# Silu of z on ScalarE straight from the PSUM bank, beside the convolution's Silu

**Trace summary.** How to read it: one execution, slowest core, us unless ns; L and a number is a source line. 1 busy time by engine, 2 the same in 40 slices (tenths; PEclk the granted TensorE clock), 3 DMA queues, 4 the chain that set the end, 5 groups by cost and what they waited for, 6 DMA issues and landing times. The chain is left out here.

```text
span 479.8 us, 8852 instructions; the slowest of 8 cores (471.4 to 479.8 us)
## 1 busy us (share of the span) xinstructions
PE 439.1 (92%) x3088; PEld 315.0 (66%) x3088; DVE 325.6 (68%) x673; ACT 248.4 (52%) x602; POOL 217.2 (45%) x253
## 2 busy tenths in 40 slices
PE   5899798699999899996898879999999999999996
PEld 2766566466777566774666658766677767676774
DVE  2696877987778876888586633358666666667433
ACT  2247564259356583671864423226455565555553
POOL 5230525565346645484386845125224444444420
PEclk9699999989999999997999959999999999999998
DMA  7910000000000000000000000031212222222100
GB/s 214 299 42 14 1 1 1 2 0 1 0 2 1 1 0 2 0 2 0 2 1 1 0 2 0 1 122 37 65 35 64 68 68 68 68 67 69 32 2 23
DMA packets 7789, 16.53 MB, mean 34 GB/s; under 512 B 1217, under 2 KB 4162, under 8 KB 7618
## 3 DMA queue, kind: packets, MB, share of 16 engines
q1 hardware_dynamic: 7600, 15.93, 11.0%
q10 hardware_dynamic: 146, 0.03, 0.1%
HBM read 15.70 MB, written 0.26 MB: 33 GB/s over the span
## 5 line engine op out<-in xcount | busy, mean ns | idle before, releaser
L1790 ACT ACTIVATE probs<-psum 128x512 f32<-128x512 f32 (+1 forms) x80 | 44.3, 553 | 47.6 <-PE psum L1653 27.4
L1900 DVE TENSOR_REDUCE part_max<-psum 128x1 f32<-128x512 f32 (+1 forms) x80 | 49.2, 633 | 28.6 <-PE psum L1628 21.4
L513 POOL TENSOR_TENSOR yv<-yv,scan 128x512 f32<-128x512 f32 x16 | 21.4, 1336 | 96.0 <-DVE scan L940 96.0
L1563 POOL TENSOR_TENSOR ex_lo<-ex_raw,ex_hi 128x768 fp32r<-128x768 f32 x22 | 41.1, 1868 | 46.9 <-ACT ex_hi L1762 46.9
L840 DVE SCALAR_TENSOR_TENSOR conv<-pre,small,conv 128x512 f32<-128x512 f32 x60 | 48.9, 871 | 0.3
L102 PE MATMUL psum<-stage 128*128 128x512 f32 (+1 forms) x80 | 36.6, 458 | 4.9 <-DVE stage L816 3.7
L690 ACT ACTIVATE yT<-psum 128x512 f32<-128x512 f32 x16 | 9.5, 595 | 56.1 <-PE psum L1272 56.1
L1262 PEld LDWEIGHTS psum<-scan 128*128 128x128 f32 x256 | 32.8, 201 | 8.2 <-issue 8.2
L1667 PE MATMUL psum<-probs,values 128*32 128x128 f32 (+3 forms) x768 | 35.0, 256 | 0.0
L503 POOL TENSOR_TENSOR scan<-scan,decay 128x512 f32<-128x512 f32 x16 | 24.4, 1524 | 22.5 <-DVE scan L921 22.4
L1580 POOL TENSOR_TENSOR h_lo<-gated,h_hi 128x256 fp32r<-128x256 f32 x22 | 16.2, 735 | 38.2 <-ACT h_hi L1838 38.2
(11 more groups left out here) (284 smaller groups left out, 1243.3 us busy)
## 6 DMA issues: line engine op xcount, KB each, us to landing
ex_raw<-in_experts SPq DMA_DIRECT2D x22, 384.0 KB, 3.3
scan<-in_factors SPq DMA_DIRECT2D x1, 2048.0 KB, 16.3
x<-in_u SPq DMA_DIRECT2D x3, 512.0 KB, 18.7
xc<-in_w_xbc SPq DMA_DIRECT2D x1, 640.0 KB, 9.2
zs<-in_w_zdt SPq DMA_DIRECT2D x1, 520.0 KB, 6.8
x<-in_u SPq DMA_DIRECT2D x2, 256.0 KB, 3.5
wo<-in_w_out SPq DMA_DIRECT2D x1, 512.0 KB, 19.7
k_parts<-in_w_own SPq DMA_DIRECT2D x1, 274.0 KB, 5.7
```

Of the source, the lines that this page charges most:

```text
L1563: nc.gpsimd.tensor_tensor(w_lo[:, e % WRING, :], w_raw[:, e % RAWS, :], w_hi[:, e % WRING, :].bitcast(F32), ALU.subtract).then_inc(w_lo_re ...
L1790: nc.scalar.activation(probs[:, n % PRING, 0:w], psum[:, B_S + n % 2, 0:w], ACT.Exp, scale=float(DH) ** -0.5).then_inc(prob_ready, 1)
L1900: nc.vector.tensor_reduce(part_max[:, p % 2, sp % SPH, first // BANK:first // BANK + 1], psum[:, MAX_BANKS[u], 0:w], AX, ALU.max).then_inc ...
```

**Timings so far.**

| stretch of core 1, us | PE busy | DVE busy | ACT busy | granted TensorE clock |
|---|---|---|---|---|
| 0 to 60 | 49.27 | 39.56 | 26.82 | 0.91 |
| 60 to 93 | 28.50 | 28.18 | 16.37 | 1.00 |
| 93 to 108 | 11.81 | 12.62 | 6.43 | 0.77 |
| 108 to 205 | 92.50 | 76.00 | 59.98 | 1.00 |
| 205 to 232 | 22.46 | 22.37 | 13.18 | 0.87 |
| 232 to 300 | 60.83 | 38.86 | 33.36 | 0.92 |
| 300 to 480 | 173.78 | 108.01 | 92.31 | 0.99 |

**Reference program.**

```python
zxbcdt = u @ W_in.T
z = zxbcdt[..., :D_INNER]
xBC = zxbcdt[..., D_INNER:D_INNER + CONV_DIM]
xBC = conv_b + sum((xp[:, w:w + l, :] * conv_w[:, w] for w in range(D_CONV)))
xBC = jax.nn.silu(xBC)
y = _chunked_ssd(x, dt, A, Bm, Cm)
y = y + x * D[None, None, :, None]
y = y * jax.nn.silu(z)
y = y * jax.lax.rsqrt(jnp.mean(y * y, axis=-1, keepdims=True) + EPS) * norm_w
return y @ W_out.T
```

**Change tried.** ScalarE writes Silu(z) into zs in one read of the bank; the tile for tanh and VectorE's z_silu are gone. For blocks 1 to 3 all four z slots of a block move to the third place of the block's third chunk, and ScalarE takes them in turn with the convolution's Silus; the high parts of the next block's transposes come after these. In block 0 the first two z are copied raw and get their Silu after the convolution's, the other two straight from the bank.

```diff
--- before.py
+++ after.py
@@ -195,6 +195,7 @@
 
 NC = T // P
 START_WARM = (6, 5, 5)
+Z_AHEAD = 2
 
 STAGE_COLS = [XT * P, XT * P, ZDT, ZDT, BLK, BLK]
 STAGE = [(KD * sum(STAGE_COLS[:n]), w) for n, w in enumerate(STAGE_COLS)]
@@ -245,7 +246,7 @@
     if c < NC and b < NB:
         s = block_slots(b)
         out += {(0, 1): s["ch"][:1], (0, 2): s["ch"][1:2], (0, 3): s["ch"][2:3], (1, 1): s["cum"] + s["ch"][3:4], (1, 2): s["ch"][4:],
-                (1, 3): s["z"][:1], (2, 1): s["z"][1:2], (2, 2): s["z"][2:]}.get((j, place), [])
+                (2, 3): s["z"]}.get((j, place), [])
     if c < NC and b + 1 < NB:
         s = block_slots(b + 1)
         out += {(3, 1): s["mix"][:2], (3, 2): s["mix"][2:]}.get((j, place), [])
@@ -259,7 +260,7 @@
 
 def first_slots():
     s = block_slots(0)
-    return s["tr"] + s["dt"] + s["ch"][:3] + s["cum"] + s["ch"][3:] + s["z"][:2] + s["mix"] + s["z"][2:]
+    return s["tr"] + s["dt"] + s["ch"][:3] + s["cum"] + s["ch"][3:] + s["z"][:Z_AHEAD] + s["mix"] + s["z"][Z_AHEAD:]
 
 
 RING = [*first_slots(), *(x for c in range(LAST_STEP) for place in PLACES for x in slots(c, place))]
@@ -335,7 +336,6 @@
         q_rot = spare[:, H * SROWS:H * (SROWS + DH)].rearrange("p (h d) -> p h d", h=H)
         q_parts = [spare[:, H * (SROWS + DH) + n * QW // 2:H * (SROWS + DH) + (n + 1) * QW // 2].rearrange("p (h d) -> p h d", h=H) for n in range(4)]
         bT, cT = sb("bT", [P, 2, BLK]), sb("cT", [P, 2, BLK])
-        th = sb("z_tanh", [P, 2, DI])
 
         dt_raw, dt_e, dt_q, dt_s, dt_p = (sb(f"dt_{n}", [P, CH * NH]) for n in ("raw", "e", "q", "s", "p"))
         dt, dA = sb("dt", [P, 2, CH * NH]), sb("dA", [P, CH, 4, NH])
@@ -512,7 +512,10 @@
                 pool.wait_ge(own_in, c + 1)
                 nc.gpsimd.tensor_tensor(yv[:, c % 2, :], yv[:, c % 2, :], xd[c % 2], ALU.add).then_inc(y_step, 1)
                 pool.wait_ge(y_step, c + 1)
-                pool.wait_ge(zs_ready, CH * b + j + 1)
+                if c < Z_AHEAD:
+                    pool.wait_ge(zs_ready, c + 1)
+                else:
+                    pool.wait_ge(ring_act, taken_by_act("z", b, j))
                 nc.gpsimd.tensor_tensor(zs[:, b % 2, j, :], yv[:, c % 2, :], zs[:, b % 2, j, :], ALU.mult).then_inc(y_ready, 1)
 
             def y_scale(c):
@@ -614,9 +617,8 @@
                         wait(act, ytr_mm, CH * (b - 1))
                         if b == 1:
                             act.wait_ge(zdt_lo_ready, 2)
-                    wait(act, zs_ready, CH * b + n - 1)
-                    nc.scalar.activation(zs[:, b % 2, n, :], src, ACT.Copy, scale=0.5)
-                    nc.scalar.activation(th[:, n % 2, :], src, ACT.Tanh, scale=0.5).then_inc(ring_act, 1)
+                    raw = b == 0 and n < Z_AHEAD
+                    nc.scalar.activation(zs[:, b % 2, n, :], src, ACT.Copy if raw else ACT.Silu).then_inc(ring_act, 1)
                 elif kind == "ch":
                     n = CHANNELS[n]
 
@@ -649,7 +651,7 @@
 
             def taken(these):
                 for slot in these:
-                    if slot[0] not in BY_DVE and slot[0] != "tr2":
+                    if slot[0] not in BY_DVE and slot[0] != "tr2" and (slot[0] != "z" or slot[1] == 0):
                         take(slot)
 
             def conv_silu(b, k):
@@ -665,6 +667,18 @@
                         act.wait_ge(xbc_lo_ready, 2)
                     nc.scalar.activation(xc[:, b % 2, n, :], conv[:, n, :], ACT.Silu, bias=conv_b[:, n:n + 1]).then_inc(xc_ready, 1)
 
+            def silus(b):
+
+                for k in range(XT):
+                    conv_silu(b, k)
+                    if b and k < CH:
+                        take(("z", b, k))
+
+            def first_gates():
+                act.wait_ge(ring_act, taken_by_act("z", 0, Z_AHEAD - 1))
+                for n in range(Z_AHEAD):
+                    nc.scalar.activation(zs[:, 0, n, :], zs[:, 0, n, :], ACT.Silu).then_inc(zs_ready, 1)
+
             def dt_exponential(b):
                 act.wait_ge(dt_abs, b + 1)
                 nc.scalar.activation(dt_e[:], dt_q[:], ACT.Exp).then_inc(dt_exp, 1)
@@ -733,9 +747,9 @@
             segment_exp(1, 0)
             taken(slots_0["z"][1:2])
             segment_exp(1, 1)
-            for k in range(XT):
-                conv_silu(0, k)
+            silus(0)
             skip(0)
+            first_gates()
             taken(slots_0["z"][2:])
             for c in range(LAST_STEP):
                 b, j = c // CH + 1, c % CH
@@ -766,19 +780,16 @@
                 if c == NC:
                     key_high(NB - 2)
                 if j == CH - 2 and b == NB - 1:
-                    for k in range(XT):
-                        conv_silu(b, k)
+                    silus(b)
                 if 0 <= c - 2 < NC and not tr2_ahead(c):
                     second_high(c - 2)
                 if c == NC - 2:
                     act.wait_ge(rope_done, NB // OT)
                     nc.scalar.activation(*key_stack(kst, s, 0, 0), ACT.Copy).then_inc(stack_act, 1)
                 if j == CH - 2 and b + 1 < NB and c < NC:
+                    silus(b)
                     for q in range(HALVES):
                         high_parts(b + 1, q)
-                if j == CH - 2 and b + 1 < NB and c < NC:
-                    for k in range(XT):
-                        conv_silu(b, k)
                 if j == 3 and CH < c < NC:
                     values_of(c // CH - 1)
                 if j == 0 and 2 * CH <= c < NC:
@@ -823,12 +834,6 @@
                 if b:
                     nc.vector.tensor_tensor(dt_raw[:, heads_at(t)], bank_of(slot)[:, D:MIXW], dt_bias[:], ALU.add)
                 nc.vector.tensor_tensor(x[:, b * CH + t, :], bank_of(slot)[:, 0:D], x[:, b * CH + t, :], ALU.add).then_inc(ring_dve, 1)
-
-            def z_silu(b, n):
-
-                dve.wait_ge(ring_act, taken_by_act("z", b, n))
-                part = zs[:, b % 2, n, :]
-                nc.vector.scalar_tensor_tensor(part, th[:, n % 2, :], 1.0, part, ALU.add, ALU.mult).then_inc(zs_ready, 1)
 
             def conv_tap(b, ks, k, w):
 
@@ -1029,17 +1034,12 @@
                                            mix_hi[:, :, 0:D].bitcast(F32), ALU.mult, ALU.subtract).then_inc(mix_lo_ready, 1)
             dve.wait_ge(rstd_first, 4)
             first_norm(1)
-            z_silu(0, 0)
-            mixed_rows(0, 0)
-            z_silu(0, 1)
-            for t in range(1, CH):
+            for t in range(CH):
                 mixed_rows(0, t)
             chunk_rows(0)
             chunk_weights(0)
             dve.wait_ge(wo_in, 16)
             nc.vector.tensor_tensor(wo[:], wo[:], norm_w[:].unsqueeze(2).broadcast_to([P, KI, D]), ALU.mult).then_inc(wo_scaled, 1)
-            z_silu(0, 2)
-            z_silu(0, 3)
             for c in range(LAST_STEP):
                 b, j = c // CH + 1, c % CH
 
@@ -1051,8 +1051,6 @@
                     for t in range(2):
                         mixed_rows(b + 1, t)
                 fills(c, 1)
-                if ahead and j == 2:
-                    z_silu(b, 0)
                 if c == NC - 1:
 
                     dve.wait_ge(xc_ready, (XT + 1) * NB)
@@ -1065,8 +1063,6 @@
                     chunk_rows(c + 1)
                 if c + 1 < NC:
                     chunk_weights(c + 1)
-                if ahead and j == 2:
-                    z_silu(b, 1)
                 if beyond and j == 3:
                     for t in range(2, CH):
                         mixed_rows(b + 1, t)
@@ -1105,15 +1101,11 @@
                 if beyond and j == 3:
                     for k in range(3):
                         dt_step_of(b + 1, k)
-                if ahead and j == 3:
-                    z_silu(b, 2)
                 if beyond and j == 3:
                     for k in range(3, 6):
                         dt_step_of(b + 1, k)
                     for k in range(6, 8):
                         dt_step_of(b + 1, k)
-                if ahead and j == 3:
-                    z_silu(b, 3)
                 if beyond and j == 3:
                     for k in range(8, 10):
                         dt_step_of(b + 1, k)
```

**After the run.** Run time went up by 3.9%.

The changed kernel takes 500.04 us against 479.72 us: 1.0393 times the time, 95% interval 1.0333 to 1.0453, so it is 3.9% slower. The profiled execution took 498.88 us; its slowest core is core 5 with a span of 497.2 us, and core 0, the fastest, has 487.1 us.

A forecast was written before the change was run, and what follows sets the result against it. The prediction took TensorE to bound the kernel where the change acts. Gains of about 6 us against costs of about 11, less perhaps 2 for overlap, gave 479.6 - 6 + 9, about 482.5 us, range 473 to 490.

The forecast's parts named there:

- The direction, a small loss: Whole kernel: about 482.5 us from 479.6; within 2% 0.74, slower 0.15, faster by over 2% 0.11.
- the cost of moving z: TensorE, end of a block's third chunk: longer y_sum wait plus bank stall, about 11 us, less perhaps 2 for overlaps.
- the wait on y_sum: TensorE, third chunk: moving the first z product away lengthens this wait by 1.65 us, 3 times, about 5 us.
- the bank wait: TensorE, third chunk: the third z product waits for ScalarE to free a ring bank; 2 us per block, 6 us.
- VectorE's relief: VectorE, mixer: sixteen products of tanh into z removed; only about 1 us per block on the path, 3 us in all.
- The high parts behind the Silus: ScalarE, third chunk: the next block's high parts come behind the Silus and are mostly hidden; no size given.
- The gain of 6 us: Whole kernel: savings from VectorE's relief, TensorE's wait for xc and the start, about 6 us together.
- TensorE's wait on xc: TensorE, mixer: the Silus end without this wait of 1.7 us.
- the start: Start of the kernel: saves about 1 us.
- The way to the other side: VectorE's freed time brings chunk rows and weights early, covers the bank wait and halves y_sum waits; about 474 us.

**Why the prediction was wrong.**

The main cause: the change moved all four z products of a block (four chunks of 128 tokens) to the end of the block's third chunk. Before, TensorE worked on them at earlier places, where it would otherwise wait for VectorE and GpSimd: on the first ahead of the wait for VectorE's y_sum, on the others behind that wait, ahead of the transposes of the second norm in two of the three blocks. With only the products moved, and tanh and VectorE's product kept, the kernel took 496.8 us, 3.7% over the kernel before; the whole change has 498.9 us, 3.9% over. With the products back at their old places and VectorE still relieved it took 485.3 us, and the first two of the third chunks that have z work beside them took 15.5 and 14.7 us, where the change has 23.7 and 23.3 and the kernel before 15.8 and 15.6.

- **The direction, a small loss, was right; the size was not.** The prediction put the move at 11 us, or 9 with overlaps, and the whole at 482.5 us with 490 us at most. The three third chunks alone lost 18.1 us on the cores compared and 20.0 us on the slowest ones, and the time rose by 19 us.
- **The step that failed: the cost of moving z.** The prediction counted two costs: the first z product no longer stands in the wait on y_sum, and the third waits for its PSUM bank. Both were sized about right. The wait grew by 1.4 us (4.8 to 6.2 and 4.1 to 5.5 us, estimated 1.65), and the bank wait is 1.6 us a block (estimated 2). What it put at nothing is the place of the second to fourth z products, behind the wait on y_sum. In the changed kernel the second norm's transposes come 7.8 us after y_sum starts, as they need GpSimd's gate, its rstd (the norm's factor) and VectorE's norm; before, these z products stood in this time. Without them TensorE idles another 3.2 us, and then has all four products, about 6 us, still to do: on the slowest cores it is 16.2 us from the transposes to the next y_sum in the first of these chunks, where it was 6.2. With the transposes put behind z, the first two such chunks fell by 3.0 and 4.5 us. The bank wait is not needed for the loss: with only the products moved, no z product waited for its bank.
- **The clock was left out as well.** Two idle stretches close together (6.2 and 3.2 us) left TensorE at the lower of its two levels, 1.2 GHz, for much of the chunk: by core the granted clock is 0.73 to 0.83 in the first of these chunks, which had 0.82 to 0.89, and 0.72 to 0.85 in the second, which had 1.00; an output projection that took 1.97 us takes 3.76 us. With products of zeros in the waits the clock stays at 1.00 in both on most cores, and the time falls from 498.9 to 491.8 us. With the transposes behind z as well it is 483.9 us, 1.1% over the kernel before. The clock also makes the cores differ: in one execution of the changed kernel the last of the three chunks takes 16.7 us on five cores, at 0.86 to 0.87, and 18.9 to 19.3 us on the three with the longest spans, at 0.74 to 0.76.
- **What VectorE's relief is worth was right in kind.** The prediction put about 1 us per block of it on the path. With the z products at their old places and VectorE relieved, the third chunks became 0.3, 0.9 and 0.0 us shorter. The 14.9 us that VectorE lost in busy time bought little, since TensorE bounds these chunks: in the changed kernel the second norm starts 2.7 us earlier after y_sum, and TensorE only waits for it. (A product of tanh into z was read as up to 1.78 us; the longest in the trace takes 2.35 us.)
- **The high parts behind the Silus are hidden, as said.** VectorE waits 8.75 us for the high parts of the next block, the longest wait in the chunk, but TensorE does not wait for what follows. That their order alone costs nothing is not shown: with them ahead of the Silus the time was 1% higher, but that kernel also applied the Silu of z later, in a second pass.
- **The gain of 6 us was too high.** TensorE's wait on xc, the convolution's output, is gone, and all chunks but the three became 2.6 us shorter together; the start, put at 1 us, gave 0.2 us on these cores.
- **The way to the other side did not come.** VectorE's freed time was to halve the waits on y_sum; they rose from 12.9 us (seven) to 16.3 us (four). The z product that shortened the three of them in third chunks is gone, and VectorE's taps of the convolution ahead of the longest take 5.13 us as before (5.14).

What stays open: about 5 us of the loss with waits filled and transposes behind z. The bank wait of 1.6 us a block is in it, and the last of the three chunks, at 18.2 us against 14.1 on the cores compared. With z copied raw out of its banks the bank wait went and that chunk took 14.6 us on one core, but the later Silus cost more elsewhere, so what the bank wait alone is worth is not shown.

**What to carry to other kernels.**

A product that an in-order engine works on between two waits is worth more than its duration: before it is moved, list which waits stand around its old place and what else could fill them, and not only what waits at the new place. An engine that is freed where another bounds the stage buys almost nothing, and the longest wait in a stage (here VectorE's 8.75 us for the high parts) need not be the one that sets its length. If TensorE's waits in a chunk grow, count the products behind them at the lower clock too.

**What the hardware showed that was not expected.**

Products of zeros in TensorE's waits made the program about 7 us faster (498.9 to 491.8 us) with nothing else changed: the granted clock of the first of the chunks that lost time was 0.73 to 0.83 without them, by core, and 1.00 on five cores, 0.85 to 0.92 on three, with them.
